# Attention A tile by tile, and the last two experts in column halves

**Profile.** One profiled execution on the slowest core, in us unless ns is written; L12 is line 12 of the kernel. 1 busy time (PEld: TensorE's weight loads), 2 busy tenths in 40 slices (PEclk: granted clock), 3 DMA queues, 4 the chain that ended last, 5 costly groups with the idle time before them and its releaser, 6 DMA issues.

```text
span 142.3 us, 2951 instructions; the slowest of 8 cores (140.7 to 142.3 us)
## 1 busy us (share of the span) xinstructions
PE 132.9 (93%) x929; PEld 106.1 (75%) x929; DVE 90.0 (63%) x340; ACT 85.3 (60%) x254; POOL 79.6 (56%) x104
## 2 busy tenths in 40 slices
PE   5997999999999999999999999899999999999950
PEld 2675754443589999998999988668888888989940
DVE  1030994106763795788779773588975268687772
ACT  3049177884679201567548459866776368796820
POOL 3019989345797987798877977233543233020150
PEclk9999999999999888889999999999999999999997
DMA  3999899962456750000000003996000000000001
GB/s 127 206 270 319 201 264 221 280 213 74 119 138 182 183 125 0 0 5 0 2 5 0 0 2 88 260 251 219 0 0 5 0 2 5 2 0 0 5 33 41
DMA packets 6911, 13.67 MB, mean 96 GB/s; under 512 B 880, under 2 KB 1904, under 8 KB 6640
## 3 DMA queue, kind: packets, MB, share of 16 engines
q1 hardware_dynamic: 6464, 13.09, 33.7%
q10 hardware_dynamic: 432, 0.39, 1.1%
HBM read 13.22 MB, written 0.26 MB: 95 GB/s over the span
## 4 chain that ended last, share of the span: by engine, by line
PE 78%; DVE 7%; DMA 6%; issue 3%; ACT 3%; SPq 1%; POOL 0%; ACTq 0%; DVEq 0%
PE s_bank L1155 9%; DMA stage<-w_b_dram 6%; PE t_bank L1166 5%; PE qk_bank L122 4%; PE qk_bank L123 3%; PE y_bank L122 3%; PE o_bank L1185 3%; PE y_bank L124 3%; PE y_bank L123 3%; PE qk_bank L124 3%; PE v_bank L122 3%; PE v_bank L124 3%; PE v_bank L123 3%; PE v_bank L1063 3%; PE y_bank L1185 3%
## 5 line engine op out<-in xcount | busy, mean ns | idle before, releaser
L410 POOL TENSOR_TENSOR w_lo<-stage,w_hi 128x512 fp32r<-128x512 f32 x24 | 30.2, 1282 | 17.1 <-ACT w_hi L470 16.9
L541 ACT ACTIVATE pt_b<-t_bank 128x128 f32<-128x128 f32 (+1 forms) x32 | 10.6, 330 | 20.3 <-PE t_bank L1166 20.2
L424 POOL TENSOR_TENSOR arena<-arena,rows_b 128x256 f32<-128x256 f32 x16 | 10.0, 622 | 19.0 <-DVE rows_b L750 19.0
L518 ACT ACTIVATE arena<-arena,rows_b 128x128 f32<-128x128 f32 (+1 forms) x32 | 14.4, 449 | 4.2 <-DVE rows_b L744 4.1
L744 DVE CUSTOM_DVE_ANT_0 arena<-s_bank,consts 128x128 f32<-128x128 f32 (+1 forms) x32 | 11.3, 354 | 8.6 <-issue 4.9
L733 DVE SCALAR_TENSOR_TENSOR qk_ring<-qk_bank,cols,consts 128x256 f32<-128x256 f32 x32 | 13.3, 477 | 4.9 <-PE qk_bank L124 4.9
L435 POOL TENSOR_TENSOR rot<-qk_ring 128x384 f32<-128x384 f32 x16 | 16.2, 1010 | 0.0
L417 POOL TENSOR_TENSOR w_lo<-stage,w_hi 128x256 fp32r<-128x256 f32 x16 | 11.7, 734 | 7.2 <-ACT w_hi L477 7.2
L470 ACT ACTIVATE w_hi<-stage 128x512 fp32r<-128x512 f32 x24 | 13.8, 627 | 2.1 <-DMA stage<-w_b_dram 2.1
L733 DVE SCALAR_TENSOR_TENSOR qk_ring<-v_bank,cols,consts 128x256 f32<-128x256 f32 x32 | 13.2, 476 | 0.0
L1166 PE MATMUL t_bank<-consts,arena 128*128 128x128 f32 x48 | 11.5, 295 | 0.6 <-ACT arena L525 0.5
(11 more groups left out here) (284 smaller groups left out, 390.8 us busy)
## 6 DMA issues: line engine op xcount, KB each, us to landing
stage<-w_b_dram SPq DMA_DIRECT2D x32, 256.0 KB, 4.7
arena<-w_moe_dram SPq DMA_DIRECT2D x2, 1024.0 KB, 10.3
qk_ring<-rows_dram SPq DMA_DIRECT2D x1, 640.0 KB, 4.4
consts<-consts_dram SPq DMA_DIRECT2D x1, 456.0 KB, 6.3
arena<-xt_dram SPq DMA_DIRECT2D x1, 256.0 KB, 3.4
arena<-w_a_dram SPq DMA_DIRECT2D x1, 256.0 KB, 5.1
xs<-x_dram SPq DMA_DIRECT2D x1, 256.0 KB, 5.2
arena<-w_out_a_dram SPq DMA_DIRECT2D x1, 256.0 KB, 5.4
```

The lines of the kernel that those rows point to most:

```text
L410: pool.tensor_tensor(w_lo[:, region(c)], stage[c % NSTAGE][:, :], w_hi[:, region(c)].bitcast(F32), ALU.subtract).then_inc(w_lo_done, 1)
L518: act.activation(probs_b[:, i, 0:n], probs_b[:, i, 0:n], ACT.Exp, bias=neg_max_b[:, i:i + 1], scale=-1.0, accum_out=row_sum_b[:, i:i + 1]) ...
```

**Old kernel.**

- time, median of 3 runs: 143.17 us (142.84 to 143.33)
- the profiled execution's own time: 144.05 us
- its span on the slowest core (core 5): 142.3 us, other cores from 140.7 us
- mean granted TensorE clock, by core: 0.972 to 0.987
- TensorE matmul busy (PE): 132.9 us, 93%
- VectorE busy (DVE): 90.0 us, 63%
- ScalarE busy (ACT): 85.3 us, 60%
- GpSimd busy (POOL): 79.6 us, 56%
- the chain that ended last: PE 78%, DVE 7%, DMA 6%, issue 3%, ACT 3%

**Task.**

```python
x = L0_attn_x                                   # (8, 256, 256)
# attn_A
q = (x @ Wq.T).reshape(b, t, 16, 16)            # 4 query heads for each of 4 key heads
k, v = ((x @ W.T).reshape(b, t, 4, 16) for W in (Wk, Wv))
att = where(mask, einsum('bkgqd,bkjd->bkgqj', q, k) / 4, -inf)   # j <= i and (j >= i - 127 or j < 4)
y = einsum('bkgqj,bkjd->bkgqd', softmax(att), v)
x = layernorm(x + y @ Wo.T)
# block B, on the normalised x
a = attention_B(layernorm(x) * ln1_w + ln1_b)   # 16 heads of 128 channels, rotary, causal, biases
h = x + a
n = layernorm(h) * ln2_w + ln2_b
comb = weights of the best 2 of 4 experts, from n @ w_gate
m = sum_e comb[:, e] * (gelu(n @ we1[e] + be1[e]) @ we2[e] + be2[e])
return layernorm(x + h + m)
```

**Modification.**

- The query weights come in two loads of two head groups each. Queries are projected for tile 0 first and for tile 1 after the first scores of tile 0; the same number of columns in all, in products half as wide.
- The separate products for the values are gone. VectorE copies the product of keys and values to SBUF, ScalarE makes the keys from the copy, and TensorE transposes its two tiles to get the values.
- The masks of A are built on the chip from one causal block of 128 x 128; identity, block and strip columns are one load. ScalarE makes the four identities before the keys, not after two weight chunks.
- The matmuls that brought x into the output bank of A are gone: VectorE adds x in the bank, ahead of the layernorm's statistics.
- Banks and the order of TensorE's work in A are rearranged, the product with `Wo` of tile 0 comes before the weighing of tile 1, a filler matmul is half as wide, and the transposes of the normalised tile 0 come before those of the heads of tile 1. `normalise_a(1)` comes after the layernorm of tile 0, and ScalarE's weight chunks are placed anew.
- For tile 1 the last two experts are both multiplied in column halves; the half of both is mixed, and then its statistics are taken.

```diff
-CONSTS, NCONST = layout(("ident", P), ("mask_b", 3 * P), ("cos", T), ("sin", T), ("before", E * E))
-MASKS_A, NMASKS_A = layout(("mask_a", 3 * P), ("strip", 2))
+CONSTS, NCONST = layout(("ident", P), ("causal", P), ("strip", 2), ("mask_b1", 2 * P), ("cos", T), ("sin", T),
+                        ("before", E * E))
+NEARLY = CONSTS["strip"][1]
...
-W_A, NW_A = layout(("wkv", KC * 2 * KV_W), ("wq", KC * C))
+QW = P + HSA
+W_A, NW_A = layout(("wkv", KC * 2 * KV_W), ("wq0", KC * QW), ("wq1", KC * QW))
...
-        m_bank_a = [s_bank[0], s_bank[1], y_bank[0], y_bank[1], t_bank, o_bank, qk_bank, s_bank[0], s_bank[1], y_bank[0], t_bank,
-                    o_bank]
-        e_bank_a = [y_bank[1], qk_bank, s_bank[0], s_bank[1], y_bank[0], t_bank, y_bank[1], qk_bank, s_bank[0], s_bank[1], o_bank,
-                    y_bank[0]]
-        max_bank_a = [y_bank[1], o_bank]
-        token_bank_a, head_bank_a, y_bank_a = [t_bank, s_bank[0]], [y_bank[1], s_bank[1]], [qk_bank, y_bank[0]]
+        m_bank_a = [s_bank[0], s_bank[1], y_bank[0], y_bank[1], qk_bank, s_bank[0], s_bank[1], y_bank[0], qk_bank, s_bank[0],
+                    s_bank[1], y_bank[0]]
+        e_bank_a = [v_bank, t_bank, o_bank, y_bank[1], t_bank, y_bank[1], s_bank[0], s_bank[1], y_bank[0], o_bank, t_bank,
+                    y_bank[1]]
+        max_bank_a = [y_bank[1], y_bank[0]]
+        token_bank_a, head_bank_a, y_bank_a = [o_bank, s_bank[0]], [o_bank, s_bank[1]], [qk_bank, y_bank[0]]
...
-        last_down = [o_bank, qk_bank]
-        down_with = [[2, 2, 4, 4], [1, 2, 3]]
-        (k_in, q_in, masks_in, ident_in, x_in, wo_a_in, consts_in, cols_in, rows_in, moe_in, be2_in) = (sem(n) for n in (
-            "k_in", "q_in", "masks_in", "ident_in", "x_in", "wo_a_in", "consts_in", "cols_in", "rows_in", "moe_in", "be2_in"))
+                   [(s_bank[0], 0), (s_bank[1], 0)]]
+        last_down = [t_bank, o_bank, s_bank[0], qk_bank]
+        down_with = [[2, 2, 4, 4], [1, 2]]
...
-                sp.dma_start(arena[:, w_a0 + W_A["wq"][0]:w_a0 + NW_A], w_a_in[:, W_A["wq"][0]:NW_A]).then_inc(q_in, 16)
+                for i in range(GH // 2):
+                    a, b = W_A[f"wq{i}"]
+                    sp.dma_start(arena[:, w_a0 + a:w_a0 + b], w_a_in[:, a:b]).then_inc(q_in[i], 16)
...
-                act.dma_start(masks_a, masks_a_in).then_inc(masks_in, 16)
-                act.dma_start(ident, consts_in_[:, 0:P]).then_inc(ident_in, 16)
+                act.dma_start(consts[:, 0:NEARLY], consts_in_[:, 0:NEARLY]).then_inc(early_in, 16)
...
-                act.wait_ge(masks_in, 16)
-                act.wait_ge(k_proj_a, 1)
-                act.activation(k_a, y_bank[1][:, 0:T], ACT.Identity, bias=strip_col(1), scale=strip_col(0))\
+                act.wait_ge(early_in, 16)
+                act.activation(ident4.rearrange("p (i n) -> p i n", n=P), ident.unsqueeze(1).broadcast_to([P, GH, P]), ACT.Copy)\
+                   .then_inc(ident_done_a, 1)
+                act.wait_ge(kv_done_a, 1)
+                act.activation(k_a, kv_a, ACT.Identity, bias=strip_col(1), scale=strip_col(0))\
                    .then_inc(k_done_a, 1)
                 for c in ACT_EARLY[0]:
                     split_high(c)
-                act.wait_ge(ident_in, 16)
-                act.activation(ident4.rearrange("p (i n) -> p i n", n=P), ident.unsqueeze(1).broadcast_to([P, GH, P]), ACT.Copy)\
-                   .then_inc(ident_done_a, 1)
-                act.wait_ge(q_proj_a, 2)
-                act.activation(q_half(1), q_psum(1), ACT.Copy, scale=strip_col(0)).then_inc(q_act_a, 1)
+                for i in range(GH // 2):
+                    act.wait_ge(q_proj_a, 2 + i + 1)
+                    act.activation(q_half(1, i), q_psum(1, i), ACT.Copy, scale=strip_col(0)).then_inc(q_act_a, 1)
...
-                act.activation(v_a[:, :, :, 0:HSA], v_bank[:, 0:TT * KV_W].rearrange("p (t g n) -> p t g n", t=TT, g=KVA),
+                act.activation(v_a[:, :, :, 0:HSA], v_bank[:, 0:TT * P].rearrange("p (t g n) -> p t g n", t=TT, g=KVA)[:, :, :, HSA:],
...
                 copy_ot_heads(1)
                 for c in ACT_LATE[0]:
                     split_high(c)
-                copy_ot(1)
                 act.wait_ge(cols_in, 16)
                 split_ht_high(0)
+                copy_ot(1)
                 copy_x1(0)
...
                         dve.wait_ge(y_a, tile + 1)
+                        dve.wait_ge(x_in, 16)
+                        dve.tensor_tensor(y_bank_a[tile][:, 0:C], y_bank_a[tile][:, 0:C], xs[:, tile, :], ALU.add).then_inc(x1_a, 1)
+                        dve.wait_ge(x1_a, tile + 1)
...
                 def mix_last(half):
-                    dve.wait_ge(half_down, half + 1)
-                    dve.wait_ge(mixed, TT * E - 1)
                     part = slice(half * P, half * P + P)
-                    dve.scalar_tensor_tensor(out=mix[:, 1, part], in0=last_down[half][:, 0:P], scalar=comb[:, 1, E - 1:E],
-                                             in1=mix[:, 1, part], op0=ALU.mult, op1=ALU.add).then_inc(half_mixed, 1)
-                    dve.wait_ge(half_mixed, half + 1)
+                    for e in (E - 2, E - 1):
+                        n = 2 * half + e - (E - 2)
+                        dve.wait_ge(half_down, n + 1)
+                        dve.wait_ge(*((bias_added, 1) if e == E - 2 else (half_mixed, n)))
+                        dve.scalar_tensor_tensor(out=mix[:, 1, part], in0=last_down[n][:, 0:P], scalar=comb[:, 1, e:e + 1],
+                                                 in1=mix[:, 1, part], op0=ALU.mult, op1=ALU.add).then_inc(half_mixed, 1)
+                    dve.wait_ge(half_mixed, 2 * half + 2)
                     dve.bn_stats(last_stats[:, half, :], mix[:, 1, part]).then_inc(last_ln, 1)
...
-                dve.wait_ge(masks_in, 16)
-                for tile in range(TT):
-                    n = P * (tile + 1)
-                    dve.tensor_copy(wide_masks[tile].rearrange("p (i n) -> p i n", n=n),
-                                    mask_a[:, keys(tile)].unsqueeze(1).broadcast_to([P, WCH // n, n])).then_inc(mask_done_a, 1)
-                dve.wait_ge(q_proj_a, 1)
-                dve.tensor_scalar(q_half(0), q_psum(0), strip_col(0), None, ALU.mult).then_inc(q_dve_a, 1)
+                dve.wait_ge(k_proj_a, 1)
+                dve.tensor_copy(kv_a, y_bank[1][:, 0:T]).then_inc(kv_done_a, 1)
+                dve.wait_ge(early_in, 16)
+                dve.tensor_copy(wide_masks[0].rearrange("p (i n) -> p i n", n=P), causal.unsqueeze(1).broadcast_to([P, GH, P]))\
+                   .then_inc(mask_done_a, 1)
+                w = wide_masks[1].rearrange("p (i k n) -> p i k n", i=2, k=TT)
+                dve.tensor_copy(w[:, :, 1, :], causal.unsqueeze(1).broadcast_to([P, 2, P])).then_inc(mask_done_a, 1)
+                dve.tensor_scalar(w[:, :, 0, SINK:P], causal[:, SINK:P].unsqueeze(1).broadcast_to([P, 2, P - SINK]), -1.0, MASKED,
+                                  ALU.mult, ALU.add).then_inc(mask_done_a, 1)
+                dve.tensor_scalar(w[:, :, 0, 0:SINK], causal[:, 0:SINK].unsqueeze(1).broadcast_to([P, 2, SINK]), 0.0, None,
+                                  ALU.mult).then_inc(mask_done_a, 1)
+                for i in range(GH // 2):
+                    dve.wait_ge(q_proj_a, i + 1)
+                    dve.tensor_scalar(q_half(0, i), q_psum(0, i), strip_col(0), None, ALU.mult).then_inc(q_dve_a, 1)
...
                 normalise_a(0)
                 for n in range(LN_COUNT):
-                    if n == LN_COUNT - 1:
-                        normalise_a(1)
                     layernorms_a(0, n)
+                normalise_a(1)
                 split_ht(0)
...
                         if m == 0:
+                            pe.wait_ge(v_done_a, 2)
+                        if m in (1, 2):
+                            pe.wait_ge(q_act_a, m)
+                        if m == 3:
                             pe.wait_ge(shifted_a, 1)
-                        if m == 10:
+                        if m == 8:
                             pe.wait_ge(shifted_a, TT)
+                        if m == 9:
...
-                def start_from_x(tile):
-                    pe.wait_ge(x_in, 16)
-                    pe.wait_ge(exp_a, (7, 11)[tile] + 1)
-                    pe.matmul(y_bank_a[tile][:, 0:C], ident, xs[:, tile, :], start=True, stop=False, skip_group_check=True)
                 def project_out_a(tile):
                     pe.wait_ge(ot_done_a, tile + 1)
                     if tile == 0:
                         pe.wait_ge(wo_a_in, 16)
+                    pe.wait_ge(*((exp_a, 8 + 1) if tile else (masked_a, 8 + 1)))
                     for k in range(KC):
-                        ins = pe.matmul(y_bank_a[tile][:, 0:C], ot_a[:, tile, k, :], wo_a[:, k, :], start=False,
+                        ins = pe.matmul(y_bank_a[tile][:, 0:C], ot_a[:, tile, k, :], wo_a[:, k, :], start=(k == 0),
```

(136 more changed lines are left out.)

60 lines of the change are left out of this document (24 added, 36 removed).

**Effect.** The edit saved 1.3% of the run time.

The changed kernel took 141.38 us (median of 4 runs, 140.86 to 141.70) against 143.23 us for the kernel before (4 runs, 142.84 to 143.33): 0.9873 of its time, 95% interval 0.9836 to 0.9910, or 1.85 us less. In many executions of the experiments some cores ran the later stages at a lower granted clock; their times are left out, and for most runs the remaining cores of the profiled execution stand for the run.

A forecast was written before the change was run, and what follows sets the result against it. TensorE was taken to bound the kernel almost everywhere (78% of the chain that ended last). Savings of 1.0 + 0.8 + 0.43 + 0.43 = 2.7 us gave 143.17 - 2.7 - 0.1 + 0.2 = 140.6 us, range 138.9 to 142.2 us.

The forecast's parts named there:

- Tile 1's queries moved: Attention A: half of the query products moves behind the first scores, at equal length in sum; no gain counted.
- Removed value products: Attention A: value products took 1.03 us, the two transposes in their place 0.25 us, so 0.8 us goes.
- Filler halved: Attention A: the filler matmul of 0.86 us on TensorE is halved, saving 0.43 us.
- x no longer by matmul: Attention A's output bank: tile 0's product saves 0.43 us, tile 1's nothing; VectorE's add, about 0.49 us, hidden for tile 0.
- Identities early: Start of attention A: identities made before keys and weight chunks close TensorE's 1.0 us wait at the first mask product.
- Second shift: Attention A: VectorE's maxima start earlier, so the second shift (0.70 us, on the chain at 23.26 us) moves up with TensorE.
- Later work moves up whole: After the early savings: later work should move up whole; 0.2 us given back for new small waits.
- The end gains 0.1 us: Kernel's end: one 0.49 us operation becomes two of about 0.36 us, starting earlier after half a product; 0.1 us gained.
- The named way to a slower result: VectorE's series before the scores and adds before both layernorms on the path, block B awaiting split weights: 143.9 us; slower 0.06.

**Why the prediction was right in the total, and wrong in its terms.**

The forecast was 140.6 us, in a range of 138.9 to 142.2 us; 141.4 us was measured, 1.85 us of the 2.6 us forecast. The direction and the range held. The sum did not hold as a mechanism, and that the total fell inside the range is partly luck: a gain put at nothing (1.8 us, tile 1's queries) stood in for three terms that were worth 0.35 us instead of 1.66 us (value products, x, filler).

**The main cause is TensorE's order of work in attention A: work that stood on its path now lies where it waits for VectorE.** The first product of block B came 2.23 us earlier. VectorE's first maximum started 3.06 us earlier, and from there to block B the kernel took 0.85 us more (23.97 to 24.82 us). Of the earlier start about 1.9 us are the queries of tile 1, which no longer stand ahead of the first scores, and 0.8 us the wait for the identities. With only the queries of tile 1 put back ahead of the first scores, the first maximum came 1.84 us later, TensorE's wait for the maxima grew from 0.4 to 2.3 us, and nothing of it was won back up to block B.

The second stretch could take in that much work at 0.85 us because the work fills waits: tile 1's queries run under the maxima of tile 0, and tile 0 is weighed and turned under the last maxima and the shift of tile 1. With only this weighing and turning put behind the shift, the stretch from the second shift to block B took 14.43 instead of 11.28 us at full clock. Of these 3.15 us about 1.7 us are the moved work; 1.5 us are two waits that the kernel before did not have either, so that run says more than the old order cost. The two costs are not to be added: each was undone alone.

**Terms of the sum.**

- *Tile 1's queries moved "at equal length in sum", no gain.* This step and the next failed most. Their length is equal, but ahead of the first scores, where TensorE waits for nothing, they cost 1.8 us, and under the maxima they are free.
- *Removed value products, 0.8 us.* They were priced by their length on the old chain (1.03 us). Back in the changed kernel they took 1.00 us and cost nothing (24.82 us from the first maximum to block B in both), as they fill a wait for the maxima. Like the next two this is a price in the changed kernel; no run took the term out of the kernel before alone.
- *Filler halved, 0.43 us.* Full width cost 0.09 us: it stands ahead of TensorE's waits for the first layernorm (0.2 us, gone with the wide filler) and for ScalarE.
- *x no longer by matmul, 0.43 us for TensorE, VectorE's add hidden.* Worth 0.26 us for both tiles. The add is not hidden: it took 0.44 us on the chain of waits, followed by the whole layernorm.
- *Identities early, 1.0 us.* The wait closed. It was 1.0 us on the slowest core and 0.78 us in the median of the eight, so the size was a little high. That making them ahead of the weight chunks closes it was only half the reason: in the kernel before with this order, the identity's own load landed only at 9.6 us on the core read, and the wait stayed at 0.62 to 1.25 us. The changed kernel also brings it in an earlier, joined load. There the early identities are worth more than the wait closed: with them late, TensorE waited 2.5 to 3.5 us, as only the queries of one tile stood ahead of the scores, and block B began 4.4 us later, part of it by a fallen clock.
- *Second shift "as much earlier as TensorE".* It came 0.5 us later (23.69 to 24.19 us), though the first maximum started 3.1 us earlier. TensorE spent the difference on work that used to follow the shift.
- *Later work moves up whole.* Of 2.23 us at block B's first product 2.09 us were left at the first product of queries and keys. From there to the experts' second layer the new code took about 0.3 us less near full clock (79.1 to 79.5 us against 79.5 to 79.6 us); which part of the change does that was not separated.
- *The end gains 0.1 us.* It lost 0.14 us. With only the last expert in column halves, as before, the end took 14.54 instead of 14.68 us on every core read. Once the last experts are ready early, VectorE's own row of operations is the path, and one of 0.49 us had become two of 0.36 us.

The named way to a slower result (VectorE's series ahead of the scores, and its adds on the path) came true only for the add, at 0.44 us on the chain. VectorE's series ended at about 9.05 us, ahead of the first scores.

Early identities and tile-by-tile queries alone, without the rest, took 143.5 us against 142.4 us for the kernel before in the same series. The first maximum came 1.2 us earlier there and block B 1.0 us later, so that this smaller head start gained nothing in the old order. What the remaining parts of the new order are worth (the earlier product with the output weights, the first tile's transposes ahead of the heads') was not separated. The Trainium skill, "Perfetto Trace Analysis", section "Optimization Strategy", says to find the gaps of the engine that bounds a stretch and what blocks it there. The runs agree and sharpen it: work put into such a gap was free (1.00 us of value products cost nothing), and work outside one was not (1.8 us of queries cost 1.8 us).

**What to carry to other kernels.**

Price a removed instruction by what TensorE would do in its place: if the next thing waits for another engine, the saving is only what exceeds that wait. When two engines alternate in a chain, look for independent work of another tile to put under each wait, and test the order itself. Splitting an operation helps only while its consumer waits for the producer; when the consumer is the path, the pieces together take longer than the whole (here one operation of 0.49 us became two of 0.36 us).

**What the runs showed of the hardware that was not expected.**

Waits of TensorE cost more than their length here. After a wait of 3.4 us for late identities the granted clock was 0.65 and 0.67 in the next 3.2 and 1.8 us, and then 1.00 again, and on a core of the same run with a wait of 2.5 us it was 0.50 for 3.2 us. After a wait of 2.3 us for the maxima it was 0.56 on one core for 3.9 us and stayed at 1.00 on another, in the same execution. With four waits of 0.7 to 0.8 us in seven microseconds, in the run with weighing and turning put back, two cores kept 1.00 and two fell, and the stretch up to block B took 1.5 and 2.8 us longer on those. A mean between 0.5 and 1 reads as a mix of two levels, 1.2 and 2.4 GHz: a group of score products of 256 columns took 0.20 us on the chain at the full one, and 0.41 us, later 0.21 us, in and behind the stretch of 0.56. The Trainium skill, "TensorE: Matmul & The Clock Gate", section "What's actually happening", has these two levels, the lower one for an idle array; the rows agree. The changed kernel, whose longest wait in attention A was 0.5 us, kept 1.00 there on all cores.

A small load can land late: 64 KB of identity, third on its queue behind 193 KB of masks, took 8.0 us from issue to landing. Joined with the block and the strip columns, as the second load on the queue, 129 KB landed in 5.3 us. Place and bytes ahead changed together, so which of them counts is not shown.
